# Attention of two chunks in one row of TensorE work, in the steady batches of a fused embedding, attention and feed-forward kernel

## What was changed

In the steady batches the heads of odd chunks get banks 2 and 6, so that two chunks can be open at once; the scores of the chunks 0 and 1 are all made first, then the crosses and attends of both chunks follow in one row, then the scores of the chunks 2 and 3, then the second row. Scores of chunk 2 use only bank 5, since bank 6 still holds heads. V gets a fifth slot, so that the third chunk of the next batch doesn't overwrite the V that the second row still reads. The first and the last batch are as before. ScalarE and VectorE have their steps in the matching order.

```diff
-        V = sb("V", [P, C, HE])
+        V = sb("V", [P, C + 1, HE])
...
         def is_start(b):
             return b.reg is None and b.fixed == 0
+        def v_slot(b, c):
+
+            return C if c == 2 and b.parity == 1 else c
+
+        def steady(b):
+            return not is_start(b) and not is_end(b)
+
+        def heads(b, c, half):
+
+            bank = (2, 6)[half] if steady(b) and c % 2 == 1 else half
+            return ps[:, bank, :].rearrange("p (b t) -> p b t", t=P)
+
+        def scores_ps(b, n):
+
+            bank = 5 + n % 2
+            if steady(b):
+                bank = 5 if 2 * G <= n < 3 * G else 6 - n % 2
+            return ps[:, bank, :].rearrange("p (h t) -> p h t", t=P)
+
         def lora_ps(b, pair):
             bank = 4 - pair if is_start(b) else 7
...
             def turn_k(b):
                 pe.wait_ge(s_krep, done(b, 1, 1))
+                if b.fixed > 1:
+                    pe.wait_ge(s_atlo, done(b + -1, 2 * C, 2 * C))
                 turn(kt_ps, lambda c: k_rep[:, c, :]).then_inc(s_ktp, 1)
             def turn_q(b):
...
                 if n == 0:
                     pe.wait_ge(s_kgrp, done(b, 1, 1))
                     pe.wait_ge(s_qhead, done(b, 1, 1))
-                if n >= 2:
+                if steady(b) and n == 3 * G:
+                    pe.wait_ge(s_atlo, done(b, 2 * C, 4))
+                elif steady(b) and 2 * G <= n < 3 * G:
+                    pe.wait_ge(s_wts, done(b, C * G, n))
+                elif n >= 2:
                     pe.wait_ge(s_wts, done(b, C * G, n - 1))
-                mm(ps[:, 5 + n % 2, :].rearrange("p (h t) -> p h t", t=P), k_group[:, g, c * P:(c + 1) * P],
+                mm(scores_ps(b, n), k_group[:, g, c * P:(c + 1) * P],
                    q_head[:, :, c * P:(c + 1) * P], start=True, stop=True).then_inc(s_wmm, 1)
             def cross(b, c, half):
                 if c > 0:
-                    pe.wait_ge(s_atlo, done(b, 2 * C, 2 * c - 1 + half))
+                    if not steady(b):
+                        pe.wait_ge(s_atlo, done(b, 2 * C, 2 * c - 1 + half))
+                    elif c > 1:
+                        pe.wait_ge(s_atlo, done(b, 2 * C, 2 * c - 3 + half))
+                    if steady(b) and c % 2 == 1 and half == 1:
+                        pe.wait_ge(s_wts, done(b, C * G, (c + 1) * G - 1))
                     if (c, half) == (1, 0):
                         pe.wait_ge(s_st, done(b, 1, 1))
                         pe.wait_ge(s_qgrp, done(b, 1, 1))
                     for i in range(2):
-                        last = mm(heads_ps[:, 4 * half + i:4 * half + 4:2, :], st[:, c - 1, i * P:(i + 1) * P],
+                        last = mm(heads(b, c, half)[:, i:4:2, :], st[:, c - 1, i * P:(i + 1) * P],
                                   q_group[:, 2 * half:2 * half + 2, c * P:(c + 1) * P], start=(i == 0), stop=False)
                     if half == 1:
                         last.then_inc(s_cross, 1)
...
                 for c in range(C - 1):
                     for g in range(G):
                         last = mm(state_ps[32 * g:32 * (g + 1), c, :], k_rep[:, c, 32 * g:32 * (g + 1)],
-                                  V[:, c, g * HG * E:(g + 1) * HG * E], start=True, stop=True,
+                                  V[:, v_slot(b, c), g * HG * E:(g + 1) * HG * E], start=True, stop=True,
                                   tile_position=(0, 32 * g))
                 last.then_inc(s_stmm, 1)
...
                 for h in range(g * HG, (g + 1) * HG):
                     half = slice(64 * (h % 2), 64 * (h % 2) + 64)
                     opens = c == 0 and h % 8 < 2
-                    last = mm(heads_ps[half, h // 2, :], V[:, c, h * E:(h + 1) * E], wts[:, c % 2, h, :],
+                    last = mm(heads(b, c, h // 8)[half, h // 2 % 4, :], V[:, v_slot(b, c), h * E:(h + 1) * E], wts[:, c % 2, h, :],
                               start=opens, stop=(h % 8 >= 6))
                 last.then_inc(s_at, 1)
...
                     if (c, i) == (3, 3):
                         do_ffn(prev, 1)
+            def rows_by_two(b):
+
+                prev, nxt = b + -1, b + 1
+                for n in range(2 * G - 1):
+                    weights(b, n // G, n % G)
+                    if n < 6:
+                        out_proj(prev, STEPS[5] + 2 * n, STEPS[5] + 2 * n + 2)
+                do_turn_y(0, nxt, 0)
+                weights(b, 1, G - 1)
+                for c in range(0, C, 2):
+                    for x in (c, c + 1):
+                        for half in range(2):
+                            cross(b, x, half)
+                    for x in (c, c + 1):
+                        for g in range(G):
+                            attend(b, x, g)
+                    if c == 0:
+                        for i in range(2 * G):
+                            weights(b, 2 + i // G, i % G)
+                            if i == 1:
+                                do_turn_y(0, nxt, 1)
+                            if i == 5:
+                                do_turn_y(1, prev, 0)
+                            if i == 6:
+                                do_turn_y(1, prev, 1)
+                            if i < 7:
+                                qkv(nxt, i)
+                            if i == 6:
+                                qkv(nxt, 7)
+                                do_ffn(prev, 0)
+                            if i == 7:
+                                qkv(nxt, 8)
+                do_ffn(prev, 1)
+
             def run(b, first, last):
                 prev, nxt = b + -1, b + 1
...
                 if not last:
                     do_lora(nxt, 1)
                 step(4)
+                if not first and not last:
+                    rows_by_two(b)
+                    misc_read.clear()
+                    return
                 if first:
                     ff_sums()
                 weights(b, 0, 0)
...
                     y_hi(0, y1_hi, nxt, 0)
                 if first:
                     states_hi(b)
+                if not first and not last:
+                    for c in range(2):
+                        heads_hi(b, c, 0)
+                        heads_hi(b, c, 1)
+                    v_copy(nxt, 0)
+                    y_hi(0, y1_hi, nxt, 1)
+                    for n in range(1, 5):
+                        v_copy(nxt, n)
+                    y_hi(1, y2_hi, prev, 0)
+                    v_copy(nxt, 5)
+                    y_hi(1, y2_hi, prev, 1)
+                    for n in range(6, 9):
+                        v_copy(nxt, n)
+                    for c in range(2, C):
+                        heads_hi(b, c, 0)
+                        heads_hi(b, c, 1)
+                    keep(b, first)
+                    return
                 for c in range(C):
                     heads_hi(b, c, 0)
                     heads_hi(b, c, 1)
...
                 dve.wait_ge(s_wmm, done(b, C * G, n + 1))
                 if c >= 2:
                     dve.wait_ge(s_at, done(b, C * G, n - 2 * G + 1))
-                tt(wts[:, c % 2, g * HG:(g + 1) * HG, :], ps[:, 5 + n % 2, :].rearrange("p (h t) -> p h t", t=P),
+                tt(wts[:, c % 2, g * HG:(g + 1) * HG, :], scores_ps(b, n),
                    causal.unsqueeze(1).to_broadcast([P, HG, P]), ALU.mult).then_inc(s_wts, 1)
             def sum_states(b):
...
             def heads_lo(b, c, half):
                 dve.wait_ge(s_athi, done(b, 2 * C, 2 * c + half + 1))
                 i = slice(4 * half, 4 * half + 4)
-                tt(at_lo[:, i, c, :], heads_ps[:, i, :], at_hi[:, i, c, :].bitcast(F32), ALU.subtract)\
+                tt(at_lo[:, i, c, :], heads(b, c, half), at_hi[:, i, c, :].bitcast(F32), ALU.subtract)\
                     .then_inc(s_atlo, 1)
             def add_ffn(b, pair):
...
                     add_lora(nxt, 0)
                 q_to_mix(b, first)
                 q_heads(b)
+                if not first and not last:
+                    mask(b, 0, 0)
+                    mask(b, 0, 1)
+                    states_to_stack(b, first)
+                    mask(b, 0, 2)
+                    mask(b, 0, 3)
+                    add_lora(nxt, 1)
+                    for g in range(G):
+                        mask(b, 1, g)
+                    lo(0, 0)
+                    add_attention(prev, 0)
+                    add_attention(prev, 1)
+                    stats(0, 0)
+                    heads_lo(b, 0, 0)
+                    heads_lo(b, 0, 1)
+                    mask(b, 2, 0)
+                    heads_lo(b, 1, 0)
+                    mask(b, 2, 1)
+                    heads_lo(b, 1, 1)
+                    mask(b, 2, 2)
+                    lo(0, 1)
+                    mask(b, 2, 3)
+                    stats(0, 1)
+                    mask(b, 3, 0)
+                    stats(1, 0)
+                    mask(b, 3, 1)
+                    lo(1, 0)
+                    mask(b, 3, 2)
+                    stats(1, 1)
+                    lo(1, 1)
```

(14 more changed lines are left out.)

## The program it belongs to

```python
h = W[x] + 2.0 * einsum('dr,rbs->bsd', lora_B, lora_A[:, x])
y = layernorm(h)
q, k = tanh(y @ W_Q) * (pi / 4), tanh(y @ W_K) * (pi / 4)   # one number per token and head
V = einsum('btd,hde->bthe', y, W_V)
heads = cos_q * cumsum(cos_k * V) + sin_q * cumsum(sin_k * V)
denom = cos_q * cumsum(cos_k) + sin_q * cumsum(sin_k) + 1e-6
h = h + einsum('deh,bthe->btd', W_O, heads / denom)
h = h + layernorm(h) @ (W_ffn + up_aux @ (lora_up @ (lora_down @ down_aux))).T + bias
```

## The kernel as it stood

| what | value |
|---|---|
| time, median of 3 | 387.7 us (387.61 to 387.91) |
| profiled execution | 388.04 us, its span 386.2 us |
| TensorE matmul busy | 377.4 us, 98% of the span |
| VectorE busy | 285.2 us, 74% |
| ScalarE busy | 194.0 us, 50% |
| granted TensorE clock | 0.998 over the span |
| chain that ended last | TensorE 87% of the span |
| TensorE waiting for the masks (`wts`) | 1.3 us in total, 2 times, longest 0.9 us |
| VectorE, 45 us of the steady part (190 to 235 us) | 33.74 us busy |
| one mask, VectorE, 128x512 | 682 ns mean; two back to back take 1.28 us |
| one pair of `stats`, VectorE | 0.74 us and 0.25 us |
| one 128x352 matmul of `qkv` | the next begins after 0.16 us |

### Profiler output for the unedited kernel

How to read it: one execution, slowest core, us unless ns; L and a number is a source line. 1 busy time by engine, 2 the same in 40 slices (tenths; PEclk the granted TensorE clock), 3 DMA queues, 4 the chain that set the end, 5 groups by cost and what they waited for, 6 DMA issues and landing times.

```text
span 386.2 us, 8637 instructions
## 1 busy us (share of the span) xinstructions
PE 377.4 (98%) x3311; PEld 343.6 (89%) x3311; DVE 285.2 (74%) x579; ACT 194.0 (50%) x376; POOL 84.6 (22%) x134
## 2 busy tenths in 40 slices
PE   7999999999999999999999999999999999999996
PEld 5687888999989999899999999899998999989995
DVE  5878856888658784788748886587847887488674
ACT  3568466635436554445546354365544545463210
POOL 5601220007200180004500072001800013001223
PEclk9999999999999999999999999999999999999999
DMA  6700020002010021001110020100210000100011
GB/s 210 213 5 2 2 58 0 2 2 57 3 56 2 1 59 56 0 2 29 29 56 2 2 56 2 56 0 2 58 54 2 2 2 0 56 0 2 2 56 55
DMA packets 8274, 12.04 MB, mean 31 GB/s; under 512 B 1051, under 2 KB 6961, under 8 KB 8241
## 3 DMA queue, kind: packets, MB, share of 16 engines
q1 hardware_dynamic: 6288, 5.94, 4.7%
q0 software_dynamic: 1536, 4.33, 4.1%
q10 hardware_dynamic: 416, 1.28, 1.0%
HBM read 7.36 MB, written 4.19 MB: 30 GB/s over the span
## 4 chain that ended last, share of the span: by engine, by line
PE 87%; ACT 4%; POOL 2%; DVE 2%; issue 2%; DMA 1%; DVEq 0%; ACTq 0%; SPq 0%
PE ps L385 82%; PE ps L457 3%; PE ps L420 2%; ACT k_group L754 1%; POOL emb L347 1%; POOL emb L311 1%; DMA idx_sb<-in_idx 1%; DVE wts L1037 1%; ACT q_group L754 1%; ACT wo_hi L754 0%; ACT st_hi L754 0%; DVE st L938 0%; ACT y_hi L754 0%; PE ps L425 0%; DVE y_lo L974 0%
## 5 line engine op out<-in xcount | busy, mean ns | idle before, releaser
L1037 DVE TENSOR_TENSOR wts<-ps,cst 128x512 f32<-128x512 f32 x128 | 84.1, 682 | 3.7 <-PE ps L385 3.1
L385 PE MATMUL ps<-wo_hi,at_hi 128*128 128x256 f32 x256 | 73.6, 287 | 0.0
L385 PE MATMUL ps<-wo_lo,at_hi 128*128 128x256 f32 x256 | 72.1, 282 | 0.0
L385 PE MATMUL ps<-wo_hi,at_lo 128*128 128x256 f32 x256 | 71.8, 281 | 0.0
L337 POOL TENSOR_TENSOR ln_ve<-ln_mv,cst 128x2 f32<-128x2 f32 (+1 forms) x33 | 6.6, 199 | 283.5 <-DVE ln_mv L967 263.7
L385 PE MATMUL ps<-wqkv_hi,y_hi 128*128 128x352 f32 x192 | 64.3, 335 | 0.8 <-DVE y_lo L974 0.8
L385 PE MATMUL ps<-wts,V 128*64 128x128 f32 x1024 | 63.0, 276 | 0.0
L385 PE MATMUL ps<-wqkv_lo,y_hi 128*128 128x352 f32 x192 | 61.9, 322 | 0.0
L385 PE MATMUL ps<-wqkv_hi,y_lo 128*128 128x352 f32 x192 | 61.6, 321 | 0.0
L1061 DVE TENSOR_TENSOR at_lo<-ps,at_hi 128x512 fp32r<-128x512 f32 x64 | 43.9, 686 | 23.6 <-ACT at_hi L754 23.4
L763 ACT ACTIVATE V<-ps,ln_rstd 128x352 f32<-128x352 f32 x64 | 35.4, 555 | 48.8 <-PE ps L385 48.7
(11 more groups left out here) (96 smaller groups left out, 608.5 us busy)
## 6 DMA issues: line engine op xcount, KB each, us to landing
out_h<-outb SPq DMA_DIRECT2D x7, 512.0 KB, 2.8
wts<-in_wqkv ACTq DMA_DIRECT2D x1, 1056.0 KB, 5.9
outb<-in_wo SPq DMA_DIRECT2D x1, 1024.0 KB, 8.2
emb<-in_table,idx_cur POOLq DMA_INDIRECT x28, 2.9
raw_ff<-in_wff SPq DMA_DIRECT2D x1, 256.0 KB, 3.0
out_h<-outb SPq DMA_DIRECT2D x1, 256.0 KB, 2.1
out_h<-outb SPq DMA_DIRECT2D x2, 128.0 KB, 1.7
cst<-in_consts ACTq DMA_DIRECT2D x1, 198.5 KB, 2.7
```

What stands on the lines that cost most here:

```text
L385: return nc.tensor.matmul(*args, skip_group_check=True, **kw)
L1037: tt(wts[:, c % 2, g * HG:(g + 1) * HG, :], ps[:, 5 + n % 2, :].rearrange("p (h t) -> p h t", t=P), causal.unsqueeze(1).to_broadcast([P, H ...
```

## On the chip

Change in run time: +1.1%.

The changed kernel takes 392.28 us (median of 4 runs, 392.15 to 392.49) against 387.81 us for the kernel before (4 runs, 387.61 to 388.19): slower by 4.5 us, ratio 1.011 with a 95% interval of 1.0083 to 1.0136.

A forecast was written before the change was run, and what follows sets the result against it. TensorE was taken to bound the kernel: 387.7 us, less 4.2 saved at row edges, plus 6.6 of new waits (1.1 us in six batches), gave 390.1, taken as 389.6 us; range 386.0 to 392.2 us.

The forecast's parts named there:

- only TensorE's own savings and new waits count: Whole kernel: TensorE, 98% of the span busy, bounds it, so only its own savings and waits the new order creates matter.
- The saving: Edges of rows of attends on TensorE: 0.35 us each; two rows fewer in six batches save about 4.2 us.
- The wait at the second turn: TensorE at the previous batch's second `turn_y`, for the shared bank: at least 0.4 us, put at 0.9 us per batch.
- the chain of the bare dependences: Start of first turn to end of its `y_lo`: 2.0 us against 1.6 us of TensorE work, so 0.4 us waiting.
- The second wait: Scores of chunk 2, with one bank, wait for the mask just before: about 0.2 us per batch, might vanish.
- The sum: Whole kernel: 387.7 - 4.2 + 6.6 = 390.1 us, taken as 389.6 us.
- The way to the other side: VectorE keeps up at the second turn, leaving 0.4 us of waiting: 385.9 us; chance of faster by over 0.2%: 0.27.
- the least wait: At the second turn, 0.4 us per batch that TensorE waits even if VectorE keeps up.

## Afterwards

### Why the kernel became slower, and what the prediction had right and wrong

The main cause is one wait for a bank of PSUM, the memory that TensorE writes its results into. In the new order the two transposes (`turn_y`) of the previous batch's feed-forward input stand one score and one piece of QKV projection apart, and both write the same bank. The second can't start before ScalarE's `y_hi` and VectorE's `y_lo`, the two copies that read the bank out, are done with the first. TensorE, whose trace before shows no idle time from 63 to 346 us, waits about 1.0 us there in each of six batches. With a bank of its own for the second transpose, and the order of all engines as it was, the kernel took 385.8 us instead of 392.3: this wait cost 6.45 us, more than the whole loss of 4.5 us. Without it the new order is 2.0 us faster than the old one (387.83 to 385.83 us by the medians; 0.6% by the ratio of the fast runs, 0.9939).

Point by point:

- **That only TensorE's own savings and new waits count.** Right. TensorE's matmul time fell from 377.4 to 375.7 us while the kernel grew by 4.5 us, at the same granted clock (0.998 and 0.999).
- **The saving: each row of attends pays about 0.35 us at its edges, so two rows fewer in six batches give 4.2 us.** Right in kind and nearly in size. When the rows were split again, in the kernel without the wait, one way in and out cost 0.34 us, and all twelve together 3.1 us, with a small wait of about 0.14 us per batch gone at the same time. 12 x 0.34 is 4.1 us. The Trainium skill says in "TensorEngine Tiling (Array Packing)", section "Key Properties", that changing the tiling mode, not just the tile, drains TensorE. The trace agrees as to the place: the attends use 64 columns of the array and their neighbours 128. That the columns are the reason is not shown: behind four transposes, which use 128 columns like their neighbours, the first matmul of QKV also takes 0.24 us to the next one instead of 0.16.
- **The wait at the second turn, at least 0.4 us and with VectorE's queue 0.9 us.** The right wait, found before the run, but sized too small. It was 0.93 to 0.97 us in the last four steady batches and 1.2 in the first two, by the distance of starts (the profile's idle times before the transpose are 0.77 to 1.05 us, some 0.16 less each), 1.04 on average, and the pipeline of TensorE loses another 0.06 when it starts again (the matmul behind the turn comes 0.41 us after it instead of 0.35). That makes 1.10. The additional 0.25 us in the first two batches goes with idle time of VectorE shortly ahead of this `y_lo` (0.33 us before a mask in one, 0.46 us before the last step of the layer norm's statistics in the other; 0.21 at most in later batches); where it comes from stays open. That 0.9 came near in the later batches is partly luck: 0.5 us of it were counted and 0.4 guessed for VectorE's gaps. VectorE needed 13.6 us from the last mask of chunk 1 to the end of the `y_lo` (218.75 to 232.36) where 12.6 was counted, TensorE 12.7 (to 231.48, where the transpose would have started) where 12.1 was, and the two errors differ by just those 0.4.
- **That the chain of the bare dependences sets 0.4 us and VectorE's queue the rest.** Shown: with `y_lo` moved ahead of one mask in VectorE's order it began 0.04 us after `y_hi` had ended (230.49 against 230.45), and the wait fell to 0.39 us. What the prediction did not see is that the feed-forward is a third user of the same bank and waits in turn, 0.37 us: that run took 391.33 us and gained only 0.95. The second transpose's own bank took both waits away.
- **The second wait, 0.2 us, for scores of chunk 2 with one bank.** Found, and a little larger. Behind two scores of chunk 2 the next matmul comes 0.08 us late each (224.20 to 224.52 and 227.13 to 227.44, where 0.24 is normal), and the crosses of chunk 1 take another 0.13 (0.70 us to the attends instead of 0.57), as bank 6 still holds a score that isn't masked. Together 0.3 us. This is read from the trace; no run took it away by itself.
- **The sum: 390.1, shaded to 389.6 as the second wait might vanish.** This is the step that failed. It did not vanish, and the wait at the second transpose was larger: the two were put at 1.1 us per batch and were 1.4. Measured: 1.10 + 0.30 - 0.68 = 0.72 us per batch, times six 4.3 us, against the 2.4 of the sum and the 1.9 forecast. The direction was right, but the 1.9 us are less than half of the 4.5 that came, and the median of 392.28 us lies just above the upper end of 392.2. A net of two terms of 4 and 7 us carries the error of both: 0.3 us per batch became 2 us.
- **The way to the other side: VectorE keeps up, 385.9 us.** It did not: in the changed kernel the `y_lo` began 0.60 us after its `y_hi` was ready (231.68 against 231.08). The 385.8 us measured with a bank of its own for the second transpose is nearly the same number by another way, as there the least wait is gone too, while the second wait of 0.3 us stays: 387.8 - 4.1 + 1.8 = 385.5 us.

The Trainium skill says in "Perfetto Trace Analysis", section "Optimization Strategy", that the same gap coming again on the engine that should be saturated can mean that there is no SBUF or PSUM for the next tile. The trace agrees: the same wait stands in all six steady batches, and one more bank took it away.

### What to carry to other kernels

When work of a saturated engine is reordered, list for each shared buffer its writers in the new order, and compare the work between two of them with the full chain that frees the buffer (here 2.0 us from the start of the transpose to the end of `y_lo`); count the next user too, as a wait moved is not a wait removed. The queue position of the releasing step counts as much as its own length: 0.56 of the 0.95 us was a single mask ahead of it. A gain from fewer ways into the attends and back (0.34 us each) is real but small, and one exposed wait per batch eats it; look for a buffer that is idle at that moment before giving the new order up.

### What the runs showed of the hardware

A way from 128-column matmuls into a row of 64-column attends and back costs 0.34 us of TensorE at a granted clock of 1.0, and none of it shows as idle time, as TensorE counts as busy all through it (with the rows split again its busy time rose from 376.0 to 378.1 us). A restart of TensorE behind a wait costs more than the wait: 0.06 us at the second transpose (0.41 us to the next matmul instead of 0.35), 0.10 at the feed-forward, when that waited (0.22 instead of 0.12). And the idle time that the profile puts in brackets before a matmul is too small by 0.17 us here (0.78 against 0.95), since it counts from the modelled end of the last matmul; the distance of starts, less the normal one, gives the true loss.
